# The second attention's scores as paired 32-row matmuls, with q and k projected once and stacked through DRAM

## The edit

q and k are projected once, in 2 matmuls for a sequence, with rows ordered by head in the unit, feature and unit. ScalarE writes the full and the rounded result, VectorE subtracts the two. SyncE writes both parts to DRAM (`pack`) and reads them back (`stack`) so that every quadrant holds, for each feature, rows for high, rest and high of q, and high, high and rest of k, and a fourth row that is 0 in q (filled by the maxima) and 1 in k. There is no `kmask`. A score matmul takes the 32 rows of one head as its contraction, and is issued next to a by-key matmul of another quadrant (`both`): 16 matmuls of 256 columns in a unit, where there were 4 of 512 and 8 of 256. The scores of the next unit's first head are computed before the maxima of a unit are transposed. Fewer steps of the start are woven into the expert stage ahead.

```diff
...
-MAXROW = 3 * DH
+ROWS = 4
+MAXROW = ROWS - 1
+SLOTS = 3
+STACK = ((0, 1, 0), (0, 0, 1))
+KEYED = (3, 0, 1, 2)
...
-    full = sb("full", [P, 2, 2, S])
-    high = sb("high", [P, 2, 2, S], F32R)
-    qst = sb("qst", [P, 2, G, S], F32R)
-    kst = sb("kst", [P, G, S], F32R)
-    kmask = [sb("kmask0", [P, HH, G, S], F32R), None]
+    full = sb("full", [P, 2, S])
+    split = sb("split", [P, 2, 2, S], F32R)
+    stacks = [sb("qst", [P, 2, G, S], F32R), sb("kst", [P, 2, G, S], F32R)]
+    qst, kst = stacks
     vaug = sb("vaug", [P, 2, IT, H, QUAD])
     nmax = qm = PT = OT = rden = att = attT = None
...
-        kmask[1] = sb("kmask1", [P, HH, G, S], F32R, late)
...
     def place(u, f):
+        if f == 0:
+            return max(UNIT * u - 1, 0)
+        if f == MAXIMA:
+            return UNIT * u + UNIT - (u == UNITS - 1)
         return UNIT * u + f
...
+        def pack(b, p, k):
+            sp.wait_ge(split_ready, 2 * b + k + 1)
+            if b >= 2:
+                sp.wait_ge(stacked[k], 16 * SLOTS * (b - 1))
+            sp.dma_start(scratch[p, k].rearrange("l e s -> e l s"), split[:, k].bitcast(F32)).then_inc(packed[k], 16)
+        def stack(b, p, k):
+            sp.wait_ge(packed[k], 16 * (b + 1))
+            if b == 0:
+                sp.wait_ge(stacks_set, 2)
+            after(sp, stacked[k], 16 * SLOTS * b)
+            if b >= 2:
+                if k == 0:
+                    sp.wait_ge(sc_read, place(G * (b - 1) - 1, MAXIMA) + 1)
+                else:
+                    sp.wait_ge(st_full, HH * G * (b - 1))
+            for slot, part in enumerate(STACK[k]):
+                sp.dma_start(stacks[k][slot:P:ROWS, p].bitcast(F32),
+                             scratch[p, k, part].rearrange("(r g) s -> r g s", g=G)).then_inc(stacked[k], 16)
         def keys(b, p):
-            sp.wait_ge(stack_ready, 4 * b + 4)
-            sp.wait_ge(kmask_zero, 1 + p)
-            after(sp, st_full, 4 * NT * (b - 1))
-            for hh in range(HH):
-                q = slice(QUAD * hh, QUAD * hh + QUAD)
-                sp.dma_start(kmask[p][q, hh, :, :].bitcast(F32), kst[q, :, :].bitcast(F32)
-                             ).then_inc(kmask_in, 16)
+            pack(b, p, 0)
+            pack(b, p, 1)
+            stack(b, p, 0)
+            stack(b, p, 1)
...
+        nc.gpsimd.memset(qst[:].bitcast(F32), 0.0).then_inc(stacks_set, 1)
+        nc.gpsimd.memset(kst[:].bitcast(F32), 1.0).then_inc(stacks_set, 1)
...
+        def low(b, k):
+            dve.wait_ge(ring_read, FILLS * b + CHUNK + k + 1)
+            nc.vector.tensor_tensor(split[:, k, 1, :], full[:, k, :], split[:, k, 0, :].bitcast(F32),
+                                    ALU.subtract).then_inc(split_ready, 1)
...
+            dve.wait_ge(sc_full, place(u, f) + 1)
+            nc.vector.tensor_reduce(nmax[:, u % 2, :, QUAD * f + MAXROW],
+                                    score_bank(u, f)[:].rearrange("p (t j) -> p t j", j=S), AX.X, ALU.max,
+                                    negate=True).then_inc(sc_read, 1)
...
-            maxima(b, 0, range(1))
-            if further:
-                statistics(b + 2, p)
-            elif more:
-                dve.wait_ge(x_new, 2)
-                next(ahead["vector"])
-            maxima(b, 0, range(1, 2))
...
+            for g in range(G):
+                u = G * b + g
+                maxima(u, 1)
+                if g == 0:
+                    if further:
+                        statistics(b + 2, p)
+                    elif more:
+                        dve.wait_ge(x_new, 2)
+                        next(ahead["vector"])
+                if g == 1 and more:
+                    low(b + 1, 1)
+                if g == 2 and begun:
+                    output(b - 1)
+                if g == 3:
+                    if further:
+                        normalize(b + 2, p)
+                    elif more:
+                        next(ahead["vector"])
+                maxima(u, 2)
+                if g == 0 and more:
+                    low(b + 1, 0)
+                if g == 3 and begun:
+                    residual(b - 1)
+                maxima(u, 3)
+                if u + 1 < UNITS:
+                    maxima(u + 1, 0)
+                less_max(u)
...
-        def chunk(b, c):
-            read(b, CHUNK + c)
-            after(act, stack_ready, 4 * b + c - 1)
-            for j in range(2):
-                g = 2 * (c % 2) + j
-                for to in (full, high):
-                    ins = nc.scalar.activation(to[:, c % 2, j, :], bank_of(CHUNK + c)[:, j * S:j * S + S],
-                                               ACT.Identity, bias=(bqR if c < 2 else bkR)[:, g:g + 1])
+        def chunk(b, k):
+            read(b, CHUNK + k)
+            after(act, packed[k], 16 * b)
+            for to in (full[:, k, :], split[:, k, 0, :]):
+                ins = nc.scalar.activation(to, bank_of(CHUNK + k)[:, 0:S], ACT.Identity, bias=(bk if k else bq)[:, 0:1])
             ins.then_inc(ring_read, 1)
...
-        def exps(b, g, fills):
-            u = 4 * b + g
+        def exps(u, k):
             after(act, pv_done, u - 1)
-            for f in fills:
-                act.wait_ge(st_full, NT * u + f + 1)
-                nc.scalar.activation(PT[:, g % 2, f].rearrange("p j i -> p (j i)"), stb[f % 2][:], ACT.Exp,
-                                     scale=SCALE).then_inc(pt_ready, 1)
+            act.wait_ge(st_full, HH * u + k + 1)
+            nc.scalar.activation(PT[:, u % 2, KEYED[k]].rearrange("p j i -> p (j i)"), stb[k % 2][:], ACT.Exp,
+                                 scale=SCALE).then_inc(pt_ready, 1)
...
-            if begun:
-                oT(b - 1, 0)
-                exps(b - 1, 3, lower)
-                exps(b - 1, 3, upper)
-            if more:
-                chunk(b + 1, 1)
-                chunk(b + 1, 2)
-            else:
-                next(ahead["scalar"])
-            exps(b, 0, lower)
-            if begun:
-                oT(b - 1, 1)
-            exps(b, 0, upper)
-            if more:
...
+            for g in range(G):
+                u = G * b + g
+                if g == 0 and begun:
+                    oT(b - 1, 0)
+                if u:
+                    exps(u - 1, 0)
+                if g == 0:
+                    if more:
+                        chunk(b + 1, 1)
+                    else:
+                        next(ahead["scalar"])
+                if u:
+                    exps(u - 1, 1)
+                if g == 1:
+                    if begun:
+                        oT(b - 1, 1)
+                    if more:
+                        values(b + 1, 1 - p)
+                    else:
+                        next(ahead["scalar"])
+                if u:
+                    exps(u - 1, 2)
+                if g == 3:
+                    if begun:
+                        attended(b - 1)
+                    if further:
+                        xT(b + 2, p)
+                    elif more:
+                        next(ahead["scalar"])
+                if u:
+                    exps(u - 1, 3)
             if further:
                 chunk(b + 2, 0)
...
-        def chunk(b, p, c):
-            to = fill(b, CHUNK + c)
-            if c == 0:
+        def chunk(b, p, k):
+            to = fill(b, CHUNK + k)
+            if k == 0:
                 pe.wait_ge(ring_read, FILLS * b + XT + 1)
-            if c == 2:
+            else:
                 pe.wait_ge(ctx_in[p], 8 * (b - p) + 16)
-            for j in range(2):
-                g = 2 * (c % 2) + j
-                w, x = (WqR, xnT) if c < 2 else (WkR, ctxT)
-                ins = nc.tensor.matmul(to[:, j * S:j * S + S], w[:, g, :], x[:, p, :], start=True, stop=True)
-            ins.then_inc(ring_full, 1)
+            w, x = (Wk, ctxT) if k else (Wq, xnT)
+            nc.tensor.matmul(to[:, 0:S], w[:], x[:, p, :], start=True, stop=True).then_inc(ring_full, 1)
...
-        def scores(b, p, g, fills):
-            if g == 0:
-                pe.wait_ge(kmask_in, 64 * (b + 1))
-            for f in fills:
-                after(pe, sc_read, place(G * b + g, f) - 1)
-                t, k = f // 2, f % 2
-                nc.tensor.matmul(score_bank(G * b + g, f)[:], qst[:, p, g, t * P:t * P + P],
-                                 kmask[p][:, 2 * k:2 * k + 2, g, :], start=True, stop=True).then_inc(sc_full, 1)
...
+        def head(hh):
+            return slice(QUAD * hh, QUAD * hh + QUAD)
+        def score(u, f, t):
+            b, g = u // G, u % G
+            if t == 0:
+                if g == 0 and f == 0:
+                    pe.wait_ge(stacked[0], 16 * SLOTS * (b + 1))
+                    pe.wait_ge(stacked[1], 16 * SLOTS * (b + 1))
+                after(pe, sc_read, place(u, f) - 1)
+            ins = nc.tensor.matmul(score_bank(u, f)[:, t * S:t * S + S], qst[head(f), b % 2, g, t * P:t * P + P],
+                                   kst[head(f), b % 2, g, :], start=True, stop=True)
```

(228 more changed lines are left out.)

86 lines of the change are left out of this document (16 added, 70 removed).

## The computation

```python
q = _split_heads(layernorm(x) @ Wq.T + bq, B)   # 8 x 16 heads x 256 x 8
k = _split_heads(ctx @ Wk.T + bk, B)
v = _split_heads(ctx @ Wv.T + bv, B)
scores = jnp.einsum('bhqd,bhkd->bhqk', q, k) * scale
attn = jax.nn.softmax(scores, axis=-1)
ctx = jnp.einsum('bhqk,bhkd->bhqd', attn, v)
x = x + ctx.transpose(0, 2, 1, 3).reshape(B, S, D) @ Wo.T + bo
```

## The kernel as it stood

| quantity | before |
|---|---|
| time, median of 3 runs | 724.86 us (717.65 to 726.96) |
| span of the profiled execution | 724.7 us |
| PE busy | 649.0 us, 90% of the span |
| DVE busy | 512.5 us, 71% |
| ACT busy | 385.1 us, 53% |
| POOL busy | 240.3 us, 33% |
| mean granted TensorE clock | 0.961 of full speed |

### One profiled run, no edit

One profiled execution on the slowest core, in us unless ns is written; L12 is line 12 of the kernel. 1 busy time (PEld: TensorE's weight loads), 2 busy tenths in 40 slices (PEclk: granted clock), 3 DMA queues, 4 the chain that ended last, 5 costly groups with the idle time before them and its releaser, 6 DMA issues. The chain is left out here.

```text
span 724.7 us, 11805 instructions
## 1 busy us (share of the span) xinstructions
PE 649.0 (90%) x3584; PEld 410.7 (57%) x3584; DVE 512.5 (71%) x1474; ACT 385.1 (53%) x788; POOL 240.3 (33%) x193
## 2 busy tenths in 40 slices
PE   2879878878879798999999799999999988999997
PEld 2456556556657454545455466666666555565654
DVE  6286786786787678787876577767777664567753
ACT  1556666566566433434335367767677642444442
POOL 5044453453447454323233400000000301444432
PEclk9789999999999879999999999999999985899999
DMA  9889988978998200000000111011310101000000
GB/s 278 258 270 299 324 238 257 291 225 255 283 300 250 85 12 0 2 0 1 0 1 1 37 37 38 13 26 37 111 30 1 30 1 33 1 7 9 15 7 22
DMA packets 88930, 74.05 MB, mean 102 GB/s; under 512 B 4979, under 2 KB 85366, under 8 KB 88870
## 3 DMA queue, kind: packets, MB, share of 16 engines
q1 hardware_dynamic: 88150, 72.71, 33.9%
q0 software_dynamic: 144, 0.52, 0.3%
q10 hardware_dynamic: 576, 0.07, 0.1%
HBM read 34.50 MB, written 30.41 MB: 90 GB/s over the span
## 5 line engine op out<-in xcount | busy, mean ns | idle before, releaser
L1779 PE MATMUL bank<-m_s_xparts,m_s_parts 128*128 128x512 f32 x360 | 126.9, 479 | 1.2 <-PEq L1269 0.9
L259 POOL TENSOR_TENSOR a_Tm<-a_T,a_rowmax 128x512 f32<-128x512 f32 x64 | 95.8, 1497 | 95.4 <-DVE a_rowmax L327 86.6
L1591 DVE SCALAR_TENSOR_TENSOR m_s_gated<-m_s_tanh,bank 128x512 f32<-128x512 f32 x84 | 57.5, 685 | 63.0 <-ACT m_s_tanh L1678 62.9
L876 DVE TENSOR_REDUCE a_nmax<-bank 128x2 f32<-128x512 f32 x128 | 87.7, 696 | 19.1 <-PE bank L1101 17.9
L997 ACT ACTIVATE a_PT<-bank 128x512 f32<-128x512 f32 x128 | 73.5, 611 | 51.6 <-PE bank L1118 51.6
L1678 ACT ACTIVATE m_s_tanh<-bank 128x512 f32<-128x512 f32 x84 | 50.1, 597 | 88.1 <-PE bank L1779 86.7
L1814 PE MATMUL bank<-m_s_hid,m_s_Wd 128*128 128x512 f32 x168 | 94.5, 648 | 0.0
L1779 PEld LDWEIGHTS bank<-m_s_xparts,m_s_parts 128*128 128x128 f32 x360 | 69.2, 199 | 37.7 <-issue 26.8
L327 DVE CUSTOM_DVE_ANT_0 a_T<-bank,a_tr 128x128 f32<-128x128 f32 (+1 forms) x256 | 75.4, 351 | 17.7 <-PE bank L571 16.9
L443 ACT COPY a_qe<-bank 128x512 f32<-128x512 f32 x96 | 54.6, 592 | 36.7 <-PE bank L560 32.2
L1464 POOL TENSOR_TENSOR m_s_hid<-m_s_scaled,m_s_bcS 128x512 f32<-128x512 f32 x32 | 40.8, 1279 | 84.2 <-DVE m_s_scaled L1602 52.5
(11 more groups left out here) (161 smaller groups left out, 1152.7 us busy)
## 6 DMA issues: line engine op xcount, KB each, us to landing
relative_scores<-a_qe SPq DMA_DIRECT2D x32, 512.0 KB, 4.9
a_tr<-relative_scores SPq DMA_DIRECT2D x32, 512.0 KB, 6.4
relative_scores<-a_qe SPq DMA_DIRECT2D x32, 256.0 KB, 4.9
a_tr<-relative_scores SPq DMA_DIRECT2D x32, 256.0 KB, 4.6
a_kmask<-a_kst SPq DMA_DIRECT2D x64, 128.0 KB, 3.9
relative_scores<-a_mask SPq DMA_DIRECT2D x8, 512.0 KB, 7.0
a_ctxT<-in_ctxT_dram SPq DMA_DIRECT2D x16, 128.0 KB, 4.0
out_dram<-X SPq DMA_DIRECT2D x4, 256.0 KB, 2.3
```

What stands on the lines that cost most here:

```text
L259: nc.gpsimd.tensor_tensor(Tm[:, g % 2, :, c], T[:, g % 2, :, c], rowmax[:, g % 2, t, :].unsqueeze(2).to_broadcast([P, HH, P * (t + 1)]), A ...
L876: nc.vector.tensor_reduce(nmax[:, g % 2, f // 2, c:c + QUAD + 1:QUAD], score_bank(u, f)[:].rearrange("p (h j) -> p h j", j=S), AX.X, ALU.m ...
L1591: nc.vector.scalar_tensor_tensor(gated[:, n % 2, :], tanh[:, n % 2, :], 1.0, gate_bank[n % 2][:], ALU.add, ALU.mult).then_inc(gated_ready, 1)
L1779: ins = nc.tensor.matmul(to, parts[:, which, wp, i, :], x[:, xp, :], start=(n == 0), stop=(n == 2))
```

## Forecast, written ahead of the run

TensorE (17.3 us a sequence) and VectorE (17.7 us with waits) were taken as nearly equal limits, interlocking imperfectly: 19 us for 23. Eight sequences give back 7.5 x 4 = 30 us, so 695 us, range 674 to 724.

## Timing with the edit

New time over old: 1.0753, so slower.

| quantity | before | after |
|---|---|---|
| time, median of 4 runs each | 725.91 us | 782.12 us (772.52 to 784.57) |
| ratio after / before, 95% interval | | 1.0753 (1.0663 to 1.0842) |
| span of the profiled execution | 724.7 us | 780.2 us |
| PE busy | 649.0 us, 90% | 687.1 us, 88% |
| DVE busy | 512.5 us, 71% | 499.6 us, 64% |

The changed kernel is 7.5% slower. The ratio uses the executions in the fast state alone, so it is not quite the quotient of the two medians. TensorE is busy for 38 us more although it was given less work. The page's second part for the changed kernel shows why: 40 equal slices of the span, each digit a busy share or the granted clock in tenths.

A forecast was written before the change was run, and what follows sets the result against it.

The forecast's parts named there:

- the sum: PE in the second attention: 22.5 us a sequence falls to about 14.3 us, plus 3 us gives 17.3 us.
- The price of a matmul: Second attention, per sequence: sixteen score matmuls at 0.42 us, sixteen by-key pairs at 0.49 us; overlap removes about 6.7 us.
- 6.7 less 3 us: TensorE, per sequence: about 6.7 us removed by overlapping quadrants, against 3 us added for tile-shape changes.
- The 3 us for changes of shape: TensorE: about twelve more tile-shape changes a sequence, entering the 32-column shape costing 0.26 us; 3 us added.
- The projections: TensorE: six of eight projection matmuls a sequence go, at 0.26 us each, saving 1.5 us.
- The waits: VectorE still waits in every unit for the transposed maxima, 2.9 us a sequence, so it needs 17.7 us.
- VectorE's 14.8 us: VectorE busy time a sequence: 17.0 us less 3.0 for stackings plus 0.8 for subtractions.
- the forecast 4: Second attention: a sequence takes 19 us for 23, so 7.5 x 4 = 30 us come back.
- TensorE sets the pace: Second attention before the change: in 23 us PE is busy for 22.5, VectorE 17.0, ScalarE 16.5.
- the bounce through DRAM: Two transfers in series at 3.9 us each and about six issues: some 11 us, fitting the period barely.
- The way that was named for a slower kernel: Quadrants run serially, twenty-four entries and exits drain at 0.26 us: PE 27 us a sequence, about 757 us; slower 0.14.

## Afterwards

### Why the prediction was wrong

The kernel was forecast at 695 us, 30 us faster, within 674 to 724 us; it took 782.12 us.

**Main cause: the granted clock, for which the sum had no term.** All terms were taken from rows at a clock of 1.00 and added as if that stayed. With 32-row score and by-key matmuls the second attention ran at 0.57 on average, at 0.50 (1.2 GHz) for most of the time and at 1.00 in short stretches, and a sequence took 31.85 us instead of 23.36 us. Widening the contraction to 128 rows, with all else in the changed kernel kept, brought the clock to 1.00 and the time to 733.9 us: 48 of the 56 us. Cutting it to 32 rows in the kernel before lowered its clock to 0.50 and took 825.05 us, with PE busy in 40.23 of 40.23 us of a sequence. With 64 rows, and the order, pairs and changes of tile shape of the changed kernel, the mean clock was 0.903 instead of 0.835. Waits do not decide: in the first attention of the kernel before, whose score matmuls have 128 rows, the clock held 1.00 with PE busy for only 49.07 of 60 us.

```profile
120.00:180.00 60.00, 49.07 (x378) 35.06 (x376) 46.96 (x186) 37.75 (x80) 28.58 (x21) 1.00 0.82 249
```

The Trainium skill, "TensorE: Matmul & The Clock Gate", Part 1, says that the clock has two levels, 1.2 and 2.4 GHz, and follows how busy the array has been. The traces agree on the levels (0.50 and 1.00); busy as a profile counts it does not predict the level, as the run with PE busy throughout at 0.50 shows. What in a 32-row matmul makes the difference was not isolated beyond its row count, nor what raised the clock to 1.00 from 520 to 528 us with 32 rows, nor whether the changes of tile shape that come with it add to it.

**The price of a matmul was read wrongly.** The prediction divided busy time by count, 0.42 us for a score matmul and 0.49 us for a by-key pair, and let overlap remove 0.42 us of a fill (one bank of scores and the by-key pair beside it), 6.7 us in a sequence. These quotients count a matmul for the whole length of its row, 0.40 us, though in the timeline of before the next one starts after 0.23 us. From the start of one score matmul to that of the next, a whole fill took 0.47 us there where fills follow one another, and 0.68 us between weighted sums. Paired, between matmuls of other shapes, a fill took 0.42 us at full clock. So a pair saved 0.05 or 0.26 us of a fill, by what stood around it. Where two paired fills followed one another, all four quadrants worked at once, and at the low clock both took 0.73 us (546.79 to 547.52 us) where one took 0.72 (468.30 to 469.02 us); none such fell in a stretch at full clock.

What overlap and the added changes of shape came to together is seen with 64 rows at full clock. PE was busy for 20.03 us in four units (a sequence's worth), 2.9 us less than in a sequence before, and six projections fewer account for about 3 us of that. So the two came to about nothing, an estimate, where 6.7 less 3 us were forecast. Against serial 128-row matmuls in the same order, at 21.65 us, pairs saved 1.6 us. The 3 us for changes of shape were not isolated; their price, 0.26 us an entry, came from 12.3 us of idle weight load, of which the row gives 4.2 us to waits for ScalarE's exponentials.

The Trainium skill, "TensorEngine Tiling (Array Packing)", Key Properties, says that tiles work in parallel and that a change of tiling mode drains the engine. The trace agrees with the first (both of a pair start at 522.35 us), and the 0.6 us for each of sixteen 128-row matmuls added between the 32-row ones, at the low clock, are in line with the second.

**The projections were undercounted.** A projection matmul was put at 0.26 us, and six fewer at 1.5 us a sequence. The row counts two instructions for each such fp32 matmul (40 in five sequences that have four), so six are worth about 3.1 us. This erred against the change and did not help it, because of the next point.

**The waits were put at VectorE, and TensorE met them.** VectorE's 14.8 us were nearly right (15.53 us busy), but the new order leaves PE to wait for VectorE's maxima, ScalarE's exponentials and ScalarE's copy of the transposed attention (`attT`): with 128 rows and full clock PE idled 2.5 of 24.17 us, and 0.46 of 23.36 us before. With 64 rows, where pairs still overlap, four consecutive units at a clock of 0.99 took 23.06 us, 0.3 us less than a sequence before and not the forecast 4. So even at a held clock the gain would have been some 2 us in all (8 x 0.3), an estimate for 64 rows.

**Right:** TensorE sets the pace (VectorE and ScalarE wait for it, 37.1 and 61.0 us in four sequences), the quadrants of a pair do work at once, and the bounce through DRAM fits the period; in those sequences no engine was seen waiting for it. The way that was named for a slower kernel, serial quadrants and drains at 757 us, is not what happened. That it pointed to the side on which the time came out was luck.

### What to carry to other kernels

Before TensorE's work is cut into matmuls of few rows, look for the granted clock as a term of its own: ask which rows of the trace show the clock that such matmuls get, and if none does, price the stage at both levels. Here removing multiplications by zero cost more than it saved: with the 96 rows of zeros the clock held 1.00, without them it was 0.50 (23.36 and 40.23 us a sequence). Take the price of a matmul from the distance between starts in a timeline, not from busy time over count, and count instructions of a row against matmuls of the source. Let paired matmuls follow one another: here, at the low clock, a fill alone between other shapes took 0.72 us and two in a row 0.73.

### What the runs showed of the hardware that was not expected

- The granted clock fell with the rows of the contraction, not with PE's busy share: 0.50 in a sequence with 32 rows, mostly serial (37.66 us) or in the old order (40.23 us, PE busy throughout), and 1.00 with 128 rows (24.17 us, PE busy for 21.65); 64 rows in pairs went between both levels, 0.67 and 0.99 in two stretches.
- Two 32-row matmuls on different quadrants start at the same time (522.35 us at full clock), and so do the four of two fills that follow one another (546.79 us). At the low clock two such fills, eight matmuls, took 0.73 us where one fill, four matmuls, took 0.72. One fill alone, at full clock, took 0.42 us, against 0.47 for serial 128-row matmuls in a stream and 0.68 between weighted sums.
- Sixteen added 128-row matmuls among the 32-row ones cost about 0.6 us each, with the clock falling to 0.50 from 0.57, and sixteen added ones of 32 rows about (33.83 - 31.85) / 16 = 0.12 us each.
